# Seeding the MLP residual into PSUM from ScalarE, with new instruction orders and 10 instead of 29 readerless matmuls, in a two-layer cross-attention kernel

### Which function is being tuned?

```python
# layer 0, per batch entry: x is 128 x 512, ctx 128 x 512, 16 heads of 32, keys from ctx and x together
q = x @ q_w + q_b;  k, v = split(concat([ctx, x]) @ kv_w + kv_b)
attn = softmax(where(mask, q @ k.T / 32, -inf))
h = attn @ v @ out_w + out_b + x
h = rmsnorm(h, postnorm_w)
y = gelu(h @ mlp_w1 + mlp_b1) @ mlp_w2 + mlp_b2 + x        # 512 -> 2048 -> 512
# layer 1: 32 query heads of 16, 8 key/value heads, keys from ctx alone
q = y @ Wq + bq;  k = ctx @ Wk + bk;  v = ctx @ Wv + bv
out = softmax(q @ k.T / 4 + mask) @ v @ Wo + bo + y
return layernorm(out) * gamma + beta
```

### What does the change do?

The banks A 0 and A 1 of the MLP's second product are opened by a matmul and filled with the residual by ScalarE, right after the first two `gelu`, and `down` accumulates onto it. `mlp_result` is then a plain copy, and ScalarE does it instead of VectorE. The code can do the same with the query bias of layer 1 (Q1), but Q1 is not in SEEDED, so VectorE still adds it. The number of readerless matmuls goes from 29, in eight places, to 10, in two. All engines get new orders, with new bank and buffer assignments: layer 0 starts its attention with entry 1's group (`scores(1)` ahead of `scores(0)`), `value1` and `key1` both stand behind the second attention output, the MLP begins with units 0, 1, 8, 9, and its first `down` products come after four `up`. Of the `copy_probs`, VectorE has 8 instead of 10 in layer 0 and 4 instead of 5 in layer 1, ScalarE 8 instead of 6 and 12 instead of 11. The rounding of V 1 goes from ScalarE to GpSimd. The diff is cut: most of the lists of bank and buffer numbers and the orders of VectorE, ScalarE and GpSimd are left out but for the lines that belong to the above.

```diff
-    ("in", 0), ("K", 0), ("in", 1), ("in", 2), ("K", 3), ("q", 1), ("q", 2), ("V", 0), ("V", 1), ("O", 1), ("m", 3),
-    ("m", 2), ("m", 4), ("m", 0), ("m", 5), ("m", 1), ("m", 7), ("m", 6), ("m", 8), ("m", 9), ("m", 10), ("m", 11),
-    ("m", 12), ("m", 14), ("m", 13), ("Q1", 1), ("Q1", 0), ("O1", 0), ("m", 15), ("O1", 1),
+    ("in", 0), ("K", 0), ("K", 1), ("K", 2), ("in", 3), ("q", 1), ("q", 3), ("V", 0), ("O", 1), ("m", 1), ("m", 2),
+    ("m", 3), ("m", 4), ("m", 5), ("m", 0), ("m", 6), ("m", 7), ("m", 8), ("m", 9), ("m", 10), ("m", 11), ("m", 12),
+    ("m", 13), ("m", 15), ("m", 14), ("Q1", 1), ("O1", 1), ("O1", 0), ("Q1", 0),
 ]
 POOL_ROUNDED = [
-    ("K", 1), ("K", 2), ("in", 3), ("q", 0), ("q", 3), ("O", 0), ("KV1",),
+    ("in", 1), ("in", 2), ("K", 3), ("q", 0), ("q", 2), ("V", 1), ("O", 0), ("KV1",),
...
-HI_MIDDLES = [3, 2, 6, 4, 7, 5, 0, 1, 8, 9, 10, 11, 12, 13, 14, 15]
-SPLIT_MIDDLES = [2, 3, 6, 4, 7, 5, 0, 1, 8, 9, 10, 11, 12, 13, 14, 15]
+POOL_SUMMED = [
+
+]
+RECIPS = [1, 0, 2, 3, 4, 5, 6, 7]
+WIDENED = [1, 0, 2, 3, 4, 5, 6, 7]
+HI_MIDDLES = [0, 1, 8, 9, 2, 3, 6, 7, 4, 5, 10, 11, 12, 13, 14, 15]
+SPLIT_MIDDLES = [0, 1, 8, 2, 3, 9, 6, 7, 4, 5, 10, 11, 12, 13, 14, 15]
 DOWNS = [
-    (0, 1), (0, 0), (1, 0), (2, 0), (3, 0), (4, 0), (5, 0), (6, 0), (7, 0), (8, 0), (1, 1), (2, 1), (3, 1), (9, 0), (4, 1),
-    (10, 0), (11, 0), (5, 1), (6, 1), (7, 1), (8, 1), (12, 0), (13, 0), (14, 0), (9, 1), (10, 1), (11, 1), (12, 1), (13, 1),
+    (0, 0), (1, 0), (0, 1), (1, 1), (2, 0), (3, 0), (4, 0), (5, 0), (6, 0), (7, 0), (8, 0), (9, 0), (2, 1), (3, 1), (4, 1),
+    (10, 0), (11, 0), (12, 0), (5, 1), (6, 1), (7, 1), (13, 0), (14, 0), (8, 1), (9, 1), (10, 1), (11, 1), (12, 1), (13, 1),
     (14, 1),
 ]
 ROOTS = [(0, 0), (0, 1), (1, 0), (1, 1)]
 OPENED = [
-    ("OP", 0), ("OP", 1), ("OP1", 0), ("OP1", 1, 0), ("OP1", 1, 1),
+    ("OP", 1), ("OP", 0), ("A", 0), ("A", 1), ("OP1", 0), ("OP1", 1, 0), ("OP1", 1, 1),
 ]
 SEEDED = [
-    ("OP", 0), ("OP", 1), ("OP1", 0), ("OP1", 1, 0), ("OP1", 1, 1),
+    ("OP", 0), ("OP", 1), ("A", 0), ("A", 1), ("OP1", 0), ("OP1", 1, 0), ("OP1", 1, 1),
...
+                    elif name == "A":
+                        act.wait_ge(resid_mlp_ready, 1)
+                    elif name == "Q1":
+                        act.wait_ge(row_loaded["bq1"], 16)
                     else:
                         act.wait_ge(resid1_ready[e], 1)
                     cols = slice(h[0] * HALF, (h[0] + 1) * HALF) if h else slice(0, H)
-                    nc.scalar.activation(bank((name, e, *h))[:, 0:cols.stop - cols.start], (resid0 if name == "OP" else resid1)[:, e, cols],
-                                         ACT.Copy).then_inc(bank_seeded, 1)
+                    frm = {"OP": resid0, "A": resid_mlp, "OP1": resid1}[name][:, e, cols] if name != "Q1" else rows["bq1"]
+                    nc.scalar.activation(bank((name, e, *h))[:, 0:cols.stop - cols.start], frm, ACT.Copy).then_inc(bank_seeded, 1)
...
+                def mlp_result(e):
+                    wait_full(act, ("A", e))
+                    nc.scalar.activation(y[:, e, :], bank(("A", e))[:, :], ACT.Copy).then_inc(emptied(("A", e)), 1)
...
                 key1_halves()
+                gelu(0)
+                seed("A", 0)
+                gelu(1)
+                seed("A", 1)
...
                 load_exp()
                 rounded(("O1", 0))
-                rounded(("m", 15))
-                rounded(("O1", 1))
+                rounded(("Q1", 0))
+                mlp_result(0)
                 turned("yT", 0, hT, N)
                 turned("QT", 0, QT, 0, float(DH1) ** -0.5)
+                mlp_result(1)
+                exp(4, 2)
                 turned("yT", 1, hT, N)
...
                 def mlp_result(e):
                     dve.wait_ge(resid_mlp_ready, 1)
                     wait_full(dve, ("A", e))
-                    nc.vector.tensor_tensor(y[:, e, :], bank(("A", e))[:, :], resid_mlp[:, e, :], ALU.add)\
-                        .then_inc(emptied(("A", e)), 1)
+                    if ("A", e) in SEEDED:
+                        last = nc.vector.tensor_copy(y[:, e, :], bank(("A", e))[:, :])
+                    else:
+                        last = nc.vector.tensor_tensor(y[:, e, :], bank(("A", e))[:, :], resid_mlp[:, e, :], ALU.add)
+                    last.then_inc(emptied(("A", e)), 1)
...
-                mlp_result(0)
+                rest(("Q1", 0))
                 turned_rest("yT", 0, hT, N)
                 query1_rows(0)
                 turned_rest("QT", 0, QT, 0, float(DH1) ** -0.5)
-                mlp_result(1)
                 mask(4, 2)
+                mask(5, 1)
+                mask(4, 0)
...
                     if f == 0:
-                        wait_free(("A", e))
+                        if ("A", e) in SEEDED:
+                            pe.wait_ge(bank_seeded, nth(SEEDED, ("A", e)))
+                        else:
+                            wait_free(("A", e))
                     for a, b in PASSES:
                         if (a, b) == (0, 0):
                             wait_hi(pe, u)
...
                         else:
                             pe.wait_ge(g_split, nth(SPLIT_MIDDLES, f))
                         mm = nc.tensor.matmul(bank(("A", e))[:, :], gs[f % GS][a][:, rows_of(e)], w[b][:, f % 2, :],
-                                              start=f == 0 and (a, b) == PASSES[0], stop=f == FC - 1 and (a, b) == PASSES[-1])
+                                              start=f == 0 and (a, b) == PASSES[0] and ("A", e) not in SEEDED,
+                                              stop=f == FC - 1 and (a, b) == PASSES[-1], skip_group_check=("A", e) in SEEDED)
...
                 query_pass(3, 2)
+                value(1, 0)
+                scores(1)
                 value(0, 0)
                 scores(0)
+                value(1, 1)
+                probs(1, 1)
                 value(0, 1)
-                scores(1)
+                probs(0, 2)
+                scores(2)
                 probs(0, 1)
+                probs(0, 3)
+                probs(0, 0)
+                inverse(0)
+                probs(1, 3)
+                inverse(1)
+                opened("OP", 1)
+                probs(1, 0)
+                probs(1, 2)
+                probs(2, 3)
                 opened("OP", 0)
-                probs(0, 3)
-                value(1, 1)
-                probs(0, 2)
-                probs(1, 2)
-                inverse(0)
-                probs(1, 0)
-                probs(0, 0)
-                scores(2)
                 attend(0)
-                probs(1, 1)
-                probs(1, 3)
-                opened("OP", 1)
-                output("OP", 0, 0, 0)
-                scores(3)
-                output("OP", 0, 0, 1)
+                probs(2, 0)
                 attend(1)
                 probs(2, 1)
-                probs(2, 3)
-                inverse(1)
-                probs(2, 0)
+                scores(3)
                 probs(2, 2)
-                value(1, 0)
+                output("OP", 0, 0, 0)
+                inverse(2)
+                output("OP", 0, 0, 1)
+                output("OP", 0, 1, 0)
+                probs(3, 1)
                 probs(3, 3)
+                output("OP", 0, 1, 1)
                 probs(3, 2)
-                probs(3, 1)
-                output("OP", 0, 1, 0)
-                output("OP", 0, 1, 1)
-                inverse(2)
+                attend(2)
                 probs(3, 0)
-                attend(2)
+                inverse(3)
                 attend(3)
-                inverse(3)
-                value1()
                 output("OP", 1, 0, 0)
                 output("OP", 1, 0, 1)
                 output("OP", 1, 1, 0)
                 output("OP", 1, 1, 1)
+                value1()
+                key1()
                 turn("nT", 0, nrm, ("OP", 0))
-                key1()
+                opened("A", 0)
+                turn("nT", 1, nrm, ("OP", 1))
                 value1_turned()
-                stay_awake(("nT", 1), 3)
-                turn("nT", 1, nrm, ("OP", 1))
-                stay_awake(("up", 2), 6)
-                up(2)
-                up(3)
-                up(6)
-                up(7)
-                up(8)
-                up(4)
-                up(5)
-                up(10)
-                up(11)
+                opened("A", 1)
+                stay_awake(("up", 0), 4)
                 up(0)
                 up(1)
-                up(12)
-                up(13)
-                down(0, 1)
-                up(14)
-                up(15)
+                up(8)
                 up(9)
                 down(0, 0)
                 down(1, 0)
+                down(0, 1)
+                down(1, 1)
+                up(2)
+                up(3)
+                up(10)
+                up(11)
                 down(2, 0)
+                up(12)
+                up(6)
+                up(7)
                 down(3, 0)
```

(291 more changed lines are left out.)

211 lines of the change are left out of this document (89 added, 122 removed), and 57 rows, old and new, of tables (FILLS, LANDED, RESTS, SPLIT_SLOTS).

### Where does the old version spend its time?

One profiled execution on the slowest core, in us unless ns is written; L12 is line 12 of the kernel. 1 busy time (PEld: TensorE's weight loads), 2 busy tenths in 40 slices (PEclk: granted clock), 3 DMA queues, 4 the chain that ended last, 5 costly groups with the idle time before them and its releaser, 6 DMA issues. The chain is left out here.

```text
span 158.9 us, 3479 instructions; the slowest of 8 cores (155.0 to 158.9 us)
## 1 busy us (share of the span) xinstructions
PE 146.6 (92%) x1184; PEld 123.0 (77%) x1184; DVE 120.6 (76%) x353; ACT 94.9 (60%) x238; POOL 36.2 (23%) x48
## 2 busy tenths in 40 slices
PE   7799999979999999899899999999999898999870
PEld 5478899969778988699799988888777676676570
DVE  0378577999889989998697570893249998999863
ACT  3343376299998998764656590520118979989400
POOL 2053022801142350360000000002007063307111
PEclk9999999999999999999999999999999999999997
DMA  4999999950030422799887800000000000000011
GB/s 130 255 316 298 323 293 370 326 192 4 0 134 2 132 45 91 224 263 323 269 339 240 283 19 0 4 0 0 0 0 4 0 2 0 4 0 0 8 69 66
DMA packets 6914, 19.97 MB, mean 126 GB/s; under 512 B 752, under 2 KB 1520, under 8 KB 6896
## 3 DMA queue, kind: packets, MB, share of 16 engines
q1 hardware_dynamic: 6896, 19.74, 38.8%
HBM read 19.22 MB, written 0.52 MB: 124 GB/s over the span
## 5 line engine op out<-in xcount | busy, mean ns | idle before, releaser
L598 ACT ACTIVATE pr<-pr,nmax 128x256 f32<-128x256 f32 (+1 forms) x64 | 28.2, 444 | 5.1 <-DVE nmax L843 5.0
L843 DVE CUSTOM_DVE_ANT_0 pr<-bank,madd 128x128 f32<-128x128 f32 (+1 forms) x96 | 25.6, 328 | 1.3 <-PE bank L1256 1.2
L1266 PE MATMUL bank<-columns_sb,pr 128*128 128x128 f32 x128 | 18.3, 277 | 2.1 <-issue 0.8
L1266 PEld LDWEIGHTS bank<-columns_sb,pr 128*128 128x128 f32 x128 | 14.0, 140 | 6.4 <-issue 5.6
L523 POOL TENSOR_TENSOR x_rows_sb<-resid,V 128x512 f32<-128x512 f32 x2 | 2.6, 1288 | 46.5 <-DVE resid L957 46.5
L598 ACT ACTIVATION_READ_ACCUMULATOR pr<-pr,nmax 128x1 f32 x64 | 12.0, 188 | 0.0
L613 ACT ACTIVATE pT<-bank 128x512 f32<-128x512 f32 x17 | 9.7, 588 | 3.0 <-PE bank L1266 2.6
L872 DVE COPY pT<-bank 128x512 f32<-128x512 f32 x15 | 9.9, 679 | 1.3 <-PE bank L1266 1.0
L529 POOL TENSOR_TENSOR pr<-pr,nmax 128x512 f32<-128x512 f32 x8 | 8.3, 1040 | 11.0 <-DVE nmax L843 11.0
L656 ACT ACTIVATE pr<-bank,columns_sb 128x256 f32<-128x256 f32 x16 | 7.3, 467 | 4.4 <-PE bank L1396 3.9
L1307 PE MATMUL bank<-hThi 128*128 128x512 f32 x29 | 8.6, 415 | 0.8 <-DVE pT L872 0.8
(11 more groups left out here) (271 smaller groups left out, 444.6 us busy)
## 6 DMA issues: line engine op xcount, KB each, us to landing
raw<-units SPq DMA_DIRECT2D x23, 512.0 KB, 8.9
pT<-units SPq DMA_DIRECT2D x4, 512.0 KB, 13.2
raw<-pieces SPq DMA_DIRECT2D x3, 512.0 KB, 7.4
V<-rows SPq DMA_DIRECT2D x4, 256.0 KB, 6.8
raw<-pieces SPq DMA_DIRECT2D x2, 256.0 KB, 3.9
x_rows_sb<-x_rows SPq DMA_DIRECT2D x1, 512.0 KB, 15.8
bv_all<-rows SPq DMA_DIRECT2D x1, 256.0 KB, 11.8
bo_all<-rows SPq DMA_DIRECT2D x1, 256.0 KB, 17.4
```

The source lines that it names most:

```text
L598: last = nc.scalar.activation(part, part, ACT.Exp, bias=nmax[t][:, j * blocks + i:j * blocks + i + 1], scale=-1.0, accum_out=den[t][:, at: ...
L843: last = nc.vector.tensor_tensor_reduce(pr[t][:, j, cols], bank(("S", n, j))[:, cols], madd[:, e, :], -scale, FAR, ALU.add, ALU.min, nmax[ ...
L1266: mm = nc.tensor.transpose(bank(("P", n, j))[:, i * P:(i + 1) * P], pr[n % 2][:, j, i * P:(i + 1) * P], ident)
```

### How long did it take before?

| | us |
|---|---|
| median of 3 timed runs | 160.01 |
| lowest, highest | 158.99, 172.82 |
| profiled execution, its own time | 160.81 |
| span of its slowest core (of 155.0 to 158.9) | 158.9 |
| TensorE busy (1184 matmuls) | 146.6 (92%) |
| VectorE busy | 120.6 (76%) |
| ScalarE busy | 94.9 (60%) |
| GpSimd busy | 36.2 (23%) |
| the 16 DMA engines, share of the span | 38.8% |

### What was expected?

VectorE and ScalarE were taken to share the limit in both attention stages, TensorE to set the MLP's pace. The terms summed to 1.5 to 3 us less; 2.1 was taken off, giving 157.7 us, range 153.8 to 161.8.

### What happened to the run time?

Change in run time: -0.49%.

The changed kernel takes 159.03 us (median of 20 runs) against 159.85 us for the kernel before; the ratio is 0.9951, with a 95% interval of 0.9929 to 0.9973. It is faster, by about 0.8 us, where 2.1 us were forecast.

A forecast was written before the change was run, and what follows sets the result against it.

The forecast's parts named there:

- better cover around the norm: Around the norm before the MLP: better cover, together with the lost wait at 79 us, may give 0.5 us more.
- a wait of 0.5 us that would vanish: TensorE's wait at 79 us, in the MLP, is lost; with better cover at the norm perhaps 0.5 us gained.
- a late weight ahead of a critical one: New orders put a late weight or copy first; two or three such waits end at 163.5 us; slower by over 2%: 0.16.
- a lighter VectorE: Attention of layer 1: VectorE, the fuller engine, loses one copy and two MLP evacuations, worth about 0.7 to 1.4 us.
- The second evacuation of the MLP: Start of layer 1's attention: this evacuation on VectorE delayed the first masks, the first did not; part of 0.7 to 1.4 us.
- most stood where TensorE would wait anyway: The 19 readerless matmuls taken out last some 4.7 us in all, but most fill time in which TensorE would wait.
- three matmuls fewer around the norm: Around the norm nine readerless matmuls become four and two openings come in: three slots fewer, at most 0.7 us.
- the copies: Layer 0's attention: VectorE loses two copies of 679 ns, but ScalarE is as full, so perhaps 0.3 us.
- the way to a slower kernel: Last half of layer 1: without fillers the granted clock falls; a few us of it end at 163.5 us; slower by over 2%: 0.16.

### Why was the prediction right in direction and wrong in size?

The prediction was 157.7 us, some 2.1 us under the time before; measured were 159.03 against 159.85 us. The time lies in the range that was given, and it was faster, but by 0.8 us.

**The main cause.** The step that failed was the MLP: the prediction put 0.5 us of gain on better cover around the norm and on a wait of 0.5 us that would vanish, and had no term for what GpSimd would run beside in the new orders. Instead the stretch from the first `up` to the last `down` grew by 1.3 us, from 49.35 to 50.7 us (medians of the cores). The wait of 0.5 us did vanish, but only two of the eight cores had had it. The new order uses weight unit 8 third. VectorE's rest of that unit then ran beside GpSimd's addition of the MLP residual (128x1024, 2.37 us), which had begun 0.37 us earlier, and took 3.09 us instead of 1.22; TensorE waited 0.74 to 1.99 us for it on six of eight cores. With the row b2 loaded earlier and that GpSimd operation moved some 37 us ahead, and nothing else, the ratio to the kernel before was 0.982 (0.975 to 0.989), 156.99 against 159.81 us, and the stretch went to 49.1 us. The same two moves in the kernel before gave 0.9998 (0.992 to 1.008): the two engines held each other up there too, 3.00 us for a pair of operations that takes 0.88, but nothing on TensorE waited for them.

That 156.99 us comes near the forecast 157.7 does not bear out the terms of its sum, which missed to both sides, as below.

The mechanism is one that the Trainium skill states, in "SBUF — State Buffer", section "Who interferes with whom": a VectorE instruction with two SBUF inputs contends with a GpSimd instruction that reads SBUF, the port pair that they share is an exclusive lock, and the order of issue decides who blocks. This case's traces agree: the rest has two inputs in SBUF, began second and ended 1.09 us after GpSimd's operation had, at 3.09 us in all. They show the same for a cast from SBUF to SBUF, 2.02 us instead of 0.28 beside the same GpSimd operation when unit 8 was loaded earlier. The same section of the Trainium skill lists `cast` among the operations that can enter a two-port mode and then contend; that this cast was in one is not shown.

**Late landing.** The prediction named one nearby way to a longer time, a late weight ahead of a critical one. Unit 8 did land late, its load standing in the queue behind units 5 to 7. That alone is little: on a core with the residual computed early and the unit as late, TensorE waited 0.26 us. With unit 8 loaded earlier and GpSimd's operation left in place, the ratio fell to 0.992 (0.9885 to 0.9956) only, and the wait stood at the rest of unit 2; on the one core where GpSimd still held up the rest of unit 8, TensorE waited 0.16 us for it. The long wait needs both, the late unit and the held-up rest.

**The attention of layer 1.** The prediction gave it 0.7 to 1.4 us, for a lighter VectorE; it gained 1.8 us, from 35.95 to 34.14. The direction was right, the reason only in part. The second evacuation of the MLP was said to delay the first masks: wrong, and the trace of the kernel before shows it. VectorE ended that evacuation and then waited 0.45 us for TensorE's first scores, on all eight cores alike (here core 2):

```profile
118.15 0.69 DVE L957 TENSOR_TENSOR resid<-bank,x_rows_sb 128x512 f32<-128x512 f32 x1
119.29 0.29 DVE L843 CUSTOM_DVE_ANT_0 pr<-bank,madd 128x128 f32<-128x128 f32 x1 [0.45 <-PE bank L1256]
```

With the residual added by VectorE again in the changed kernel, that stretch is 34.23 us, 0.1 us longer, as VectorE still waits 0.34 us there; and the two openings that the seeding needs cost 0.5 us ahead of the MLP. The named part of the change thus brings nothing that the times can show: the total of the kernel without it was 0.9957 of the kernel before (0.991 to 1.0), like that of the changed kernel.

**The readerless matmuls.** The prediction said that most stood where TensorE would wait anyway. That held: 20 of them, some 5 us, taken out of the kernel before, shortened the attention of layer 1 by 0.6 us, and the total not measurably (1.0007, 0.996 to 1.006). (The prediction counted 18 in that stage; there are 20. The changed kernel has none of them, but six in another place of the stage.) What is left of the 1.8 us, some 1.1 or more, is put down to the new orders and bank assignments, with the moved copies of the probabilities among them; no run took those apart.

**Layer 0 and the norm.** Forecast were up to 0.7 us for three matmuls fewer around the norm, the two openings counted in, and perhaps 0.3 for the copies; measured are 0.3 us together, and 0.8 without the openings.

**The clock.** It was named as the way to a slower kernel, and it happened, but on single cores: in the profiled execution one core ran at 0.50 of full clock, 1.2 GHz, for some 3 us and lost 1.57 us. In the 17 executions of the changed kernel that the ratio uses, the slowest core was one with a mean clock of 0.984 to 0.986 in four, and those four were the longest, 159.76 to 160.12 us; the other 13 lie between 158.32 and 159.57. By this the low clock would be about 0.3 us of the mean, an estimate: in one of the 13 the slowest core had a mean clock of 0.979 and the time was 158.67 us. The kernel before showed no such stretch on any core of its profiled execution, except behind its last matmuls. The same drop on one core of the kernel before without 20 readerless matmuls cost 0.87 us. It can also follow the wait of the main cause: with the residual added by VectorE again, one core waited 2.34 us for the rest of unit 8, the granted clock was 0.50 for some 3 us right after, and its stretch from first `up` to last `down` took 53.85 us, where a core with a wait of 2.06 us took 51.69. That the missing readerless matmuls caused the drop in the changed kernel was not tried.

### What carries over to other kernels?

Before a new order is judged by the engine that is full, look at what each operation of GpSimd will run beside: here an operation of VectorE with two SBUF inputs that followed it by 0.4 us took on its whole remaining length, 3.1 us instead of 1.2. Whether that costs anything depends on who waits for VectorE then. In this kernel the better place was beside VectorE work with one input in PSUM, the masks of layer 0, which kept their 0.41 us. The margin is thin there too: on one core GpSimd began 0.20 us ahead of a rest of layer 0, which then took 3.27 us. Moving an evacuation off a busy engine gained nothing here, as it can gain only if that engine is not waiting for the next product at that moment: look at the idle time beside the operation, not at the engine's busy share of the stage.

### What did the runs show of the hardware that was not expected?

Whether two engines collide can be a toss-up between cores that run the same program. In the changed kernel GpSimd's first residual (128x1024) and VectorE's rest of the second value unit start within 2 us of each other, on six of the eight cores within 0.8. On core 1 GpSimd was first, and VectorE's operation took 3.17 us:

```profile
26.96 3.17 DVE L827 TENSOR_TENSOR ring5lo<-pT,ring5hi 128x1024 fp32r<-128x1024 f32 x1
```

```profile
26.66 2.39 POOL L513 TENSOR_TENSOR resid<-x_rows_sb,bo_all 128x1024 f32<-128x1024 f32 x1 [3.44 <-DMA bo_all<-rows]
```

On core 2 VectorE was first by 0.75 us, took 1.21 us, and GpSimd's took 2.73:

```profile
26.85 1.21 DVE L827 TENSOR_TENSOR ring5lo<-pT,ring5hi 128x1024 fp32r<-128x1024 f32 x1
```

```profile
27.60 2.73 POOL L513 TENSOR_TENSOR resid<-x_rows_sb,bo_all 128x1024 f32<-128x1024 f32 x1 [3.43 <-DMA bo_all<-rows]
```

Both cores on which VectorE's operation was seen to take over 3.1 us, 1 and 5, needed 39.65 and 39.73 us from the first scores to the first up, the other six 38.7 to 38.8. GpSimd starts when a row of 256 KB has landed, on the eight cores between 25.7 and 27.7 us.

The traces of the variants bear the link out. Three executions of variants of the changed kernel have nearly the same layer 0 (two with the MLP residual early, one with unit 8 early); with the changed kernel's own that makes 32 cores. On 15 of them this rest took 2.70 to 3.35 us, and each of these needed 39.2 to 39.9 us from the first scores to the first up; on the other 17 it took at most 2.13 us, and they needed 38.7 to 38.8. It is a link and not yet a proof: no run removed this collision alone, and with the residual added by VectorE again, where most cores needed 38.3 us, one needed 39.2 with a rest of 1.83 us.
